# Transpose copies from VectorE to ScalarE, and two pieces of work exchanged in the expert loop

**Profiler page.** How to read it: one execution, slowest core, us unless ns; L and a number is a source line. 1 busy time by engine, 2 the same in 40 slices (tenths; PEclk the granted TensorE clock), 3 DMA queues, 4 the chain that set the end, 5 groups by cost and what they waited for, 6 DMA issues and landing times.

```text
span 1284.3 us, 17393 instructions; the slowest of 8 cores (1274.8 to 1284.3 us)
## 1 busy us (share of the span) xinstructions
PE 912.7 (71%) x5698; PEld 554.3 (43%) x5760; DVE 734.0 (57%) x1445; ACT 417.5 (33%) x865; POOL 94.7 (7%) x236
## 2 busy tenths in 40 slices
PE   0221246666555478898898898898899799799874
PEld 0111134545444463553463454454455365365331
DVE  4777766666666545445555564574563663653543
ACT  3444433333222335206305404503512522522102
POOL 0000001111111100000000000000000000000000
PEclk9999997777777789899899999899899899899887
DMA  3333435787876895454584585484574665744570
GB/s 101 103 111 115 124 119 114 195 208 191 208 173 172 204 246 208 149 197 148 181 282 148 196 259 159 161 254 164 193 236 167 226 215 162 250 156 173 205 254 33
DMA packets 39977, 229.80 MB, mean 179 GB/s; under 512 B 6096, under 2 KB 8144, under 8 KB 30672
## 3 DMA queue, kind: packets, MB, share of 16 engines
q0 software_dynamic: 19584, 167.78, 42.7%
q1 hardware_dynamic: 20304, 60.91, 14.9%
HBM read 220.28 MB, written 25.17 MB: 191 GB/s over the span
## 4 chain that ended last, share of the span: by engine, by line
PE 52%; DVE 29%; ACT 8%; issue 7%; DMA 3%; DVEq 1%; SPq 0%; ACTq 0%; POOL 0%; POOLq 0%
PE pb L501 23%; PE pb L605 21%; DVE qwb L271 5%; PE pb L659 4%; DVE xn_fm L414 3%; DVE sC L267 3%; DVE sC L555 2%; PE pb L277 2%; DVE wvT L292 2%; DVE wkT L292 2%; DVE sD L539 2%; DVE moe L621 2%; DVE sD L549 2%; DMA ebuf<-escr 1%; ACT sA L348 1%
## 5 line engine op out<-in xcount | busy, mean ns | idle before, releaser
L605 PE MATMUL pb<-ebuf,xn_fm 128*128 128x512 bf16 x1994 | 471.2, 395 | 59.9 <-DVE moe L621 37.8
L605 PEld LDWEIGHTS pb<-ebuf,xn_fm 128*128 128x128 bf16 x2048 | 205.2, 101 | 318.4 <-issue 102.6
L621 DVE SCALAR_TENSOR_TENSOR moe<-pb,ohb,moe 128x512 bf16<-128x512 f32 x224 | 167.8, 749 | 74.8 <-PE pb L605 60.5
L277 PE MATMUL pb<-identb,qwb 128*128 128x128 bf16 x384 | 48.6, 306 | 213.2 <-DVE qwb L271 213.2
L501 PE MATMUL pb<-xn_fm,wkT 128*128 128x256 bf16 x1024 | 133.0, 298 | 8.1 <-DVE xn_fm L414 8.1
L277 PEld LDWEIGHTS pb<-identb,qwb 128*128 128x128 bf16 x384 | 37.2, 137 | 224.5 <-issue 224.5
L501 PEld LDWEIGHTS pb<-xn_fm,wkT 128*128 128x128 bf16 x1024 | 108.9, 107 | 32.3 <-issue 10.0
L501 PE MATMUL pb<-xn_fm,wvT 128*128 128x256 bf16 x1024 | 114.4, 273 | 2.7 <-DVE sC L523 2.7
L501 PEld LDWEIGHTS pb<-xn_fm,wvT 128*128 128x128 bf16 x1024 | 100.2, 98 | 16.0 <-issue 3.0
L583 POOL DMA_DIRECT2D ebuf<-escr x64 | 33.9, 530 | 738.0 <-PE pb L605 679.7
L257 ACT ACTIVATE sA<-stageQ 128x1024 f32<-128x1024 f32 x48 | 50.7, 1056 | 102.7 <-DVE sC L267 99.0
(11 more groups left out here) (101 smaller groups left out, 839.0 us busy)
## 6 DMA issues: line engine op xcount, KB each, us to landing
ebuf<-escr POOLq DMA_DIRECT2D x64, 2048.0 KB, 10.2
ebuf<-ewt POOLq DMA_DIRECT2D x64, 256.0 KB, 15.4
escr<-ebuf POOLq DMA_DIRECT2D x8, 2048.0 KB, 7.5
stageQ<-wk SPq DMA_DIRECT2D x16, 512.0 KB, 3.2
stageQ<-wv SPq DMA_DIRECT2D x16, 512.0 KB, 3.2
xb<-xpre SPq DMA_DIRECT2D x16, 512.0 KB, 10.6
xb<-xmain SPq DMA_DIRECT2D x16, 512.0 KB, 13.5
stageQ<-xmain SPq DMA_DIRECT2D x16, 512.0 KB, 11.6
```

Source lines behind the costliest of these rows:

```text
L277: return [e.matmul(bank[:, i2 * 128:(i2 + 1) * 128], qwbf[:, (4 * q + i2) * 128:(4 * q + i2 + 1) * 128], ident[:], start=True, stop=True) ...
L605: ins.append(e.matmul(bank[:, 0:512], xnf[:, kc * ST + j * 128: kc * ST + (j + 1) * 128], kbuf[:, kc * D + nh * 512: kc * D + nh * 512 + 512],
L621: e.scalar_tensor_tensor(dst, bank[:, 0:512], ohcol, src2, ALU.mult, ALU.add)],
```

**Starting point.**

| | before |
|---|---|
| time, two runs | 1285.66 and 1330.17 us |
| time of the profiled execution | 1285.92 us |
| its span, slowest core | 1284.3 us (cores 1274.8 to 1284.3) |
| PE (TensorE matmul) busy | 912.7 us, 71% |
| DVE (VectorE) busy | 734.0 us, 57% |
| ACT (ScalarE) busy | 417.5 us, 33% |
| chain that ended last | PE 52%, DVE 29%, ACT 8%, issue 7%, DMA 3% |
| granted TensorE clock, eight cores | 0.902 to 0.913 |

**Computes.**

```python
def reference(x, Wr, Wk, Wv, Wo, decay, ln_w, gate_w, expert_w):
    xn = layernorm(x)                                  # x: (4, 4096, 1024)
    # recurrent layer; bitlinear uses ternary weights times a row scale
    r = sigmoid(bitlinear(xn, Wr)); k = bitlinear(xn, Wk); v = bitlinear(xn, Wv)
    scale = exp(positions[:, None] * log(sigmoid(decay))[None, :])
    state = cumsum(k * v / clip(scale, 1e-10, None), axis=1) * scale
    s = bitlinear(rmsnorm(r * state, ln_w), Wo)
    # mixture: 8 experts, all computed, one-hot choice by the gate's argmax
    onehot = one_hot(argmax(xn @ gate_w.T), 8)
    f = xn + einsum('bsef,bse->bsf', einsum('bsh,efh->bsef', xn, expert_w), onehot)
    return x + s * silu(f)
```

**Change tried.** The copy of a transposed bank goes from VectorE (`tensor_copy`) to ScalarE (`copy`), in the prefix and in the main steps. In the hooks of the main steps, transposes and gate of the next block (`front_A`) come ahead of expert 3 instead of expert 4, and sigmoid and SiLU multiply of the block before (`emit_tail2a`) ahead of expert 4 instead of expert 3.

```diff
@@ -410,8 +410,8 @@
                 op("tensor", trg, reads=[f"xn_tm{pp}", "ident"], writes=[f"p{g % 2}"])
-                op("vector", lambda e, g=g, bank=bank, xnf=xnf: [
-                    e.tensor_copy(xnf[:, (2 * g) * ST:(2 * g + 2) * ST], bank[:, 0:512])],
+                op("scalar", lambda e, g=g, bank=bank, xnf=xnf: [
+                    e.copy(xnf[:, (2 * g) * ST:(2 * g + 2) * ST], bank[:, 0:512])],
                     reads=[f"p{g % 2}"], writes=[f"xn_fm{pp}"])
@@ -784,12 +784,12 @@
             def h3():
+                if st + 1 < NST:
+                    front_A(st + 1)
+
+            def h4():
                 if st > 0:
                     emit_tail2a(st - 1, pp0)
-
-            def h4():
-                if st + 1 < NST:
-                    front_A(st + 1)
```

**Predicted.** TensorE was taken as the limit, standing still while bank copies wait in VectorE's queue. Savings of 16 us in main steps, 7 in the prefix and 1 in the first main block: 24 off 1285.9, predicted 1262 us, range 1250 to 1283.

**Outcome.** New time over old: 0.9846, so faster.

The changed kernel takes 1267.17 us (median), the kernel before 1286.45 us: the ratio of the two is 0.9846, 95% interval 0.9814 to 0.9878. The change makes the kernel faster by 1.5%, some 19 us. Medians are over all runs, while ratios and intervals leave out runs in the slower state, in which the cores of one die run at a lower clock, so the two can differ in the last digit.

What follows compares the result with a forecast made beforehand.

Steps and rivals of the forecast that it cites:

- this wait: In the main step shown, TensorE waits 2.48 us for the first copy, which stands in VectorE's queue.
- the main term: Main steps: end of expert 2 to expert 3 takes about 3.6 us, saving 2.3 us in seven steps, 16 us.
- slow first matmuls after the gap: Behind the transposes and gate: eight matmuls in 3.57 us move to expert 3 and are not saved.
- The prefix: Faster, unqueued ScalarE copies bring the projection forward by about 0.9 us in each of eight steps, 7 us.
- the first main block: In the first main block, the ScalarE copies save about 1 us more.
- Expert 4's load: Main steps: issued at 808.21, it arrives at about 818.4 us, just when expert 4 would start; may eat into the gain.
- The way to the slower side: Main steps: gate and SiLU delay VectorE's accumulations; TensorE waits 6 us in seven steps, 42 us back, about 1304 us.

**Why the prediction was right, and where it was not.**

**The main cause.** The kernel is faster because the copies left VectorE's in-order queue: with the copies moved to ScalarE and nothing else, it took 1259.2 us against 1287.0, while the exchange of the hooks alone took 1278.8. On VectorE a copy stood behind the SiLU multiplies and the accumulations of expert 3, and TensorE stood with it; with the SiLU taken from ahead of it, and the copies still on VectorE, TensorE's wait for the first copy fell from 2.91 to 1.22 us (means over six steps and eight cores; 0.60 with the copies on ScalarE) and the kernel took 1272.2. The prediction read this wait as the cost, and that step held.

**The size of the main term.** The forecast was that from the end of expert 2 to expert 3 transposes, copies and gate would take 3.6 us instead of 5.9, which saves 2.3 us in each of seven steps. Measured over six steps and eight cores, first transpose to next expert took 4.34 us instead of 6.33; but in the new order TensorE first waits 0.6 us for the normalized block, so from the end of expert 2 it is 4.95, and the term is worth 1.4 us and not 2.3. The forecast took ScalarE to be free when the transposes come; in fact TensorE arrives before ScalarE has written the normalized block, and the first copy then waits for the exponential behind it.

**What the forecast put at nothing.** The step became shorter by 3.42 us, so some 2.0 us came from elsewhere. TensorE's waits ahead of the experts, for their loads and for VectorE, fell from 6.00 to 5.24 us a step. Most of this is the wait for VectorE, 3.68 to 3.00; it comes with the exchange, since it was 2.65 with the exchange alone and 4.44 with the copies alone. With only the SiLU moved it was 4.06, which points to the earlier place of the transposes; no run moves them alone. And TensorE's busy time, for the same matmuls, fell by 1.29 us.

**The slow matmuls.** The prediction said that TensorE's slow first matmuls after the gap move to expert 3 and are not saved. They moved, but more than half was saved. Before, TensorE was busy 8.85 us with the one expert behind the stop; in the changed kernel 14.73 us with two. An expert without the slowdown took 7.0 us (below), so by an estimate from these means the slowdown fell from 1.85 to 0.7 us a step. In the changed kernel the clock still falls; from the windows view, core 4, the stop and then experts 3 and 4: from:to, length, busy time and number of instructions of five engines, then the granted clock (0.78 and 0.86), the DMA engines' busy share and GB/s:

```profile
795.90:801.20 5.30, 2.15 (x33) 1.61 (x35) 2.50 (x4) 4.14 (x6) 0.00 (x0) 0.78 0.92 359
801.20:817.00 15.80, 15.75 (x62) 6.76 (x63) 8.11 (x15) 12.80 (x34) 0.53 (x1) 0.86 0.33 119
```

The slowdown goes with how long TensorE stands idle at the transposes and the gate (the stop), though not strictly: with the stop at 4.95, 4.38, 3.01, 2.84 and 1.95 us a step (exchange alone, kernel before, changed kernel, SiLU taken from ahead of the copies, copies alone) the busy time was 88.6, 89.3, 88.0, 87.8 and 87.1 us for the same matmuls. Filling the stop of the kernel before with 14 matmuls whose result is thrown away, and changing nothing else, brought the kernel from 1290.2 to 1277.6 us, and the time from the first matmul of expert 4 to the next projection from 8.88 to 7.01 us, so the clock is shown as the cause. The Trainium skill, page "TensorE: Matmul & The Clock Gate", Part 1, says that a gate passes the array 1.2 or 2.4 GHz by how busy it has been; the trace agrees: granted clock 0.71 in the mean of the expert behind the unfilled stop, between the two levels, and 1.00 behind the filled one.

**The exchange.** Forecast as part of the gain, it took back some 8 us of what the copies alone bring (1267.2 against 1259.2). The sum of idle time doesn't show it: 8.75 us a step with the exchange, 8.69 without, because the wait for VectorE ahead of the experts became shorter while the stop grew from 1.95 to 3.01. The step is longer by 0.97 us, nearly all of it because TensorE is busy longer (87.96 against 87.05): the matmuls after the longer stop are slower. The exponential of 1.9 us ahead of the copies on ScalarE is the part to blame: with it moved behind the gate, the kernel with the exchange took 1258.1 us.

**The prefix.** Forecast: 7 us saved, because the ScalarE copies are faster and unqueued, and 1 us more in the first main block. Measured: the prefix became 1.5 us longer. Its first block loses 1.9 us, because there the copies stand behind the same exponential; this is the slowest core of the changed kernel:

```profile
180.75 1.91 ACT L517 ACTIVATE sB<-sA 128x2048 f32<-128x2048 f32 x1 [4.12 <-DVE sA L512]
182.57 1.24 ACT L414 CAST xn_fm<-pb 128x512 bf16<-128x512 f32 x2
```

In the other seven blocks the time from first transpose to projection fell by 0.22 us and not by 0.9 (4.29 to 4.07, means over eight cores). All that stood ahead of the copies on VectorE there was the writing of the transposed weights, and TensorE's own transposes wait for that too, for 0.95 and 0.65 us in one block with the copies on either engine. The `wk` projection then took 9.43 instead of 9.25 us, which leaves 0.04. The step that failed is the word "unqueued": the queue was read in the main step, and assumed in the prefix. The copies of the first main block wait for the same exponential, and there the time from first transpose to projection grew from 4.35 to 4.72 us, where 1 us less was forecast.

**The two dangers named.** Expert 4's load, just in time by the forecast, did not hold the step up: the wait for loads fell from 2.26 to 2.18 us a step, and less than 0.1 us of it lies at experts 3 and 4. The way to the slower side, VectorE's gate work and SiLU ahead of the accumulations of experts 3 and 4, did not come: TensorE's wait for VectorE at these two experts was 0.03 us a step and behind them 1.83, the same as before, where the danger was put at 6 us more.

**The total.** That the predicted 1262 us was only 5 us low is in part luck, because errors of opposite sign largely cancelled. The main steps were to give 16 us and gave 20.5 in six periods and about 1.7 up to the first of them, more than half of it by ways that the forecast did not have; the prefix and the first main block were to give 8 us and cost 1.5 instead, and the last step cost another 1.3.

**What to carry to other kernels.**

A copy on the path of TensorE belongs on the engine whose queue is empty when the bank is full: look at what stands ahead of it in that queue at that moment, in every place where the code runs, since a shared helper has another queue ahead of it in each. When two edits come together, time each alone: here the exchange, which by itself gained 8 us, cost 8 us on top of the copies, and the gain of 19 us hid that. In this kernel a stop of TensorE cost its own length and slow matmuls after it, so compare busy time beside idle time, for the same matmuls.

**What was not expected of the hardware.**

That useless work makes the kernel faster: 14 added matmuls of 128x512 in each of seven steps, 0.9% less time (ratio 0.9906, 0.9875 to 0.9937). The Trainium skill, page "Perfetto Trace Analysis", section "Optimizing Scalar/DVE Operations", gives a smaller fixed cost of access to PSUM for ScalarE (about 51 ns) than for VectorE (about 125 ns). The trace agrees in direction: the same copy of a 128x512 bank took 583 ns on ScalarE and 689 ns on VectorE. At four copies a step that is 0.4 us, a small part of the 4.4 us that moving them brought.
